# A new instruction order on all engines and another closing of the last two batches, in a one-core graph-convolution kernel

**Profile.** One profiled execution on the slowest core, in us unless ns is written; L12 is line 12 of the kernel. 1 busy time (PEld: TensorE's weight loads), 2 busy tenths in 40 slices (PEclk: granted clock), 3 DMA queues, 4 the chain that ended last, 5 costly groups with the idle time before them and its releaser, 6 DMA issues.

```text
span 470.5 us, 7952 instructions
## 1 busy us (share of the span) xinstructions
PE 451.5 (96%) x2078; PEld 353.0 (75%) x2078; DVE 422.9 (90%) x776; ACT 333.0 (71%) x561; POOL 206.7 (44%) x580
## 2 busy tenths in 40 slices
PE   6689899999999999999999999999999999999994
PEld 6367678787787878778787878878787877878883
DVE  6999989999999999999999999999999999878454
ACT  3588866868697786869688686869768586964540
POOL 0230624626454552635465372645446274544131
PEclk9799889999999999999999999999999999999998
DMA  8900026072452527253261616245260622122224
GB/s 313 411 19 2 1 91 229 40 265 94 169 191 91 185 101 254 84 220 137 100 256 65 235 56 265 92 153 204 89 259 8 267 91 102 79 89 91 90 91 182
DMA packets 18330, 67.75 MB, mean 144 GB/s; under 512 B 1408, under 2 KB 1792, under 8 KB 18304
## 3 DMA queue, kind: packets, MB, share of 16 engines
q1 hardware_dynamic: 18304, 67.44, 38.0%
HBM read 33.88 MB, written 33.55 MB: 143 GB/s over the span
## 4 chain that ended last, share of the span: by engine, by line
PE 86%; DVE 8%; issue 3%; DMA 1%; ACT 0%; POOL 0%; DVEq 0%; POOLq 0%
PE ps_main L982 72%; PE ps_fv L1070 11%; PE ps_top L1051 3%; DVE stats L680 3%; DVE h_lo L866 1%; DMA x_sb<-x_in 1%; PE ps_main L994 1%; DVE sim_rest L648 1%; DVE found L659 1%; DVE x_sb L758 1%; DVE r_lo L774 1%; DVE top L638 0%; DVE top L654 0%; DVE mv L687 0%; ACT sim L386 0%
## 5 line engine op out<-in xcount | busy, mean ns | idle before, releaser
L441 ACT ACTIVATE r_f<-ps_main,relu_bias 128x1024 f32<-128x1024 f32 x64 | 71.1, 1114 | 105.9 <-PE ps_main L982 70.6
L583 POOL TENSOR_TENSOR x_sb<-x_sb,delta 128x2 f32 x256 | 58.0, 267 | 88.7 <-DVE x_sb L758 63.5
L562 POOL TENSOR_TENSOR cols<-h_hi,h_lo 128x2 f32 x256 | 55.8, 258 | 72.0 <-DVE idx L665 64.2
L758 DVE SCALAR_TENSOR_TENSOR x_sb<-ps_main,bias,x_sb 128x1024 f32<-128x1024 f32 x63 | 80.6, 1279 | 7.1 <-PE ps_main L982 5.9
L408 ACT ACTIVATE h_f<-x_sb,neg_mr,rstd 128x1024 f32<-128x1024 f32 x64 | 78.8, 1233 | 8.6 <-DVE neg_mr L699 8.6
L535 POOL TENSOR_TENSOR h_lo<-h_f,h_hi 128x1024 fp32r<-128x1024 f32 x28 | 69.0, 2463 | 35.7 <-ACT h_hi L418 35.7
L774 DVE SCALAR_TENSOR_TENSOR r_lo<-r_f,r,r_hi 128x1024 fp32r<-128x1024 f32 x64 | 81.1, 1269 | 3.2 <-ACT r_hi L451 3.2
L680 DVE BATCH_NORM_STATS2 stats<-x_sb 128x6 f32<-128x512 f32 x128 | 81.5, 679 | 2.3 <-DMA x_sb<-x_in 2.3
L982 PE MATMUL ps_main<-h_hi,w_lo 128*128 128x512 f32 x256 | 82.7, 405 | 0.1
L982 PE MATMUL ps_main<-h_hi,w_hi 128*128 128x512 f32 x256 | 81.2, 399 | 0.0
L982 PE MATMUL ps_main<-r_hi,w_lo 128*128 128x512 f32 x252 | 79.2, 396 | 0.0
(11 more groups left out here) (69 smaller groups left out, 496.7 us busy)
## 6 DMA issues: line engine op xcount, KB each, us to landing
out<-x_sb SPq DMA_DIRECT2D x31, 1024.0 KB, 4.0
x_sb<-x_in SPq DMA_DIRECT2D x30, 1024.0 KB, 5.0
x_sb<-x_in SPq DMA_DIRECT2D x4, 512.0 KB, 5.3
out<-x_sb SPq DMA_DIRECT2D x1, 512.0 KB, 4.7
out<-x_sb SPq DMA_DIRECT2D x2, 256.0 KB, 4.8
w_t<-w_t_in SPq DMA_DIRECT2D x1, 256.0 KB, 8.4
ident<-ident_in SPq DMA_DIRECT2D x1, 64.0 KB, 16.1
bias<-b_in SPq DMA_DIRECT2D x2, 1.0 KB, 8.5
```

The costliest lines, as they stand in the source:

```text
L441: nc.scalar.activation(r_f[:, e, m], ps_main[:, m * N:(m + 1) * N], ACT.Relu, bias=relu_bias[:, g, m, e:e + 1], scale=1.0 / DEG ** 2, accu ...
L562: last = nc.gpsimd.tensor_tensor(cols[:, g, :, e, t:t + 1], h_hi[:, sl, :, bass.ds(v, 1)].bitcast(F32), h_lo[:, sl, :, bass.ds(v, 1)].bitc ...
L583: last = nc.gpsimd.tensor_tensor(x_sb[:, i, :, bass.ds(v, 1)], x_sb[:, i, :, bass.ds(v, 1)], delta[:, after, :, e, t:t + 1], ALU.subtract)
L758: nc.vector.scalar_tensor_tensor(out=part, in0=ps_main[:, m * N:(m + 1) * N], scalar=bias2[:, m:m + 1], in1=part, op0=ALU.add, op1=ALU.add ...
```

**Timings so far.**

| | before |
|---|---|
| time, median of 3 runs | 471.5 us (471.15 to 473.74) |
| time of the profiled execution | 472.48 us |
| its span in the profile | 470.5 us |
| TensorE (PE) busy | 451.5 us, 96% |
| VectorE (DVE) busy | 422.9 us, 90% |
| ScalarE (ACT) busy | 333.0 us, 71% |
| GpSimd (POOL) busy | 206.7 us, 44% |
| mean granted TensorE clock | 0.983 |

**Computes.**

```python
def _construct_adj(x, k):
    fv = x.mean(axis=1)
    nf = fv / jnp.linalg.norm(fv, axis=1, keepdims=True)
    sim = nf[:, :, None] * nf[:, None, :]
    _, idx = jax.lax.top_k(sim, kk + 1)
    idx = idx[..., 1:]
    adj = jnp.zeros((Bn, Nn, Nn), x.dtype).at[b_ix, r_ix, idx].set(1.0)
    adj = jnp.maximum(adj, jnp.swapaxes(adj, 1, 2))
    return adj.at[:, d, d].set(1.0)

def _gc(x, adj, W, b):
    deg = adj.sum(axis=2, keepdims=True)
    h = x @ W.T + b
    return jnp.einsum('bij,bjh->bih', adj / deg, h)

h = jnp.maximum(_layernorm(x, axis=-1), 0.0)
h1 = relu(_gc(swap(h), graph, adj, b1))
return x + swap(_gc(h1, graph, adj, b2))
```

**Patch.** VectorE, ScalarE and GpSimd get another order of work in `opening` and `pair`. In the opening GpSimd takes over two of the subtractions that make `h_lo` for batches 2 and 3. In each pair VectorE takes `out_half` of the earlier batch ahead of `sum_top`, the whole statistics of a batch ahead of the small vectors, and the indices' end (`top_clamp`) behind one `low_r` and a `fix`. The pairs now end at the last batch, and what follows stands in a `closing` on each engine. The last two batches are corrected on GpSimd ahead of their output, which VectorE then adds and SyncE stores by halves of the rows; the first half of the last product goes into the banks of the row sums (`ps_fv`), the second into the first two banks of `ps_main`. The flag for the general case is read two batches earlier. ScalarE's opening, left out below, is reordered in the same way: the first `norm_h` and `high_h` come ahead of the copy of the weights.

```diff
@@ -80,7 +80,7 @@
         with eng.Fori(0, TURNS) as turn:
             for k in range(LOOP0, LOOP0 + 8, 2):
                 pair(Step(k, turn))
-        for k in range(LOOP0 + 8 * TURNS, B + 2, 2):
+        for k in range(LOOP0 + 8 * TURNS, B, 2):
             pair(Step(k))
     with ExitStack() as ctx:
...
@@ -364,9 +364,12 @@
                     sp.wait_ge(x_stored[i], turn * 16 + 16)
                     sp.dma_start(x_sb[:, i], x_dram[bass.ds(turn * XS + (XS + i), 1)].rearrange("b p c n -> p (b c) n")
                                  ).then_inc(x_loaded[i], 16)
-            for i in range(XS - 1):
+            for i in range(XS - 2):
                 sp.wait_ge(q["fixed"], B - XS + i + 1)
                 sp.dma_start(out_dram[B - XS + i], x_sb[:, i]).then_inc(x_stored[i], 16)
+            for c in range(C):
+                sp.wait_ge(q["out_done"], C * (B - 2) + c + 1)
+                sp.dma_start(out_dram[B - 2][:, c], x_sb[:, XS - 2, c]).then_inc(x_stored[XS - 2], 16)
             sp.wait_ge(q["out_done"], C * B - 1)
             sp.dma_start(out_dram[B - 1][:, 0], x_sb[:, XS - 1, 0]).then_inc(x_stored[XS - 1], 16)
             for nh in range(NH):
...
@@ -456,21 +459,21 @@
                 norm_h(s, 3, 1)
                 high_h(s, 3, 0)
                 high_h(s, 3, 1)
+                count_positive(s, 0)
                 relu_half(s, 0, 0)
                 relu_half(s, 0, 1)
+                copy_sums(s, 2)
                 high_r(s, 0, 0)
+                relu_tops(s, 0)
                 high_r(s, 0, 1)
-                count_positive(s, 0)
-                copy_sums(s, 2)
-                relu_tops(s, 0)
-                relu_tops(s, 1)
                 relu_half(s, 1, 0)
                 high_r(s, 1, 0)
+                relu_tops(s, 1)
                 relu_half(s, 1, 1)
                 norm_h(s, 4, 0)
-                high_r(s, 1, 1)
                 norm_h(s, 4, 1)
                 high_h(s, 4, 0)
+                high_r(s, 1, 1)
                 high_h(s, 4, 1)
...
@@ -566,14 +569,12 @@
             def fix_tops(s, off):
-                if s.has(off, B) and not (isinstance(s.turn, int) and s.k + off == B - 1):
-                    fix_batch(s, off)
-
-            def fix_batch(s, off):
+                if not s.has(off, B):
+                    return
                 bb = s.k + off
                 i, e, after = bb % XS, bb % 2, (bb // 2 + 1) % 2
                 nodes = load_idx(e, bb // 2 % PAIRS)
-                last_batch = isinstance(s.turn, int) and bb == B - 1
+                last_batch = isinstance(s.turn, int) and bb >= B - 2
                 if last_batch:
                     hold("delta_ready", s.pair(off, C, C))
                 else:
@@ -584,9 +585,6 @@
                                                    delta[:, after, :, e, t:t + 1], ALU.subtract)
                 last.then_inc(q["last_fixed" if last_batch else "fixed"], 1)
-            def last_fix(s):
-                if isinstance(s.turn, int) and s.k == B:
-                    fix_batch(s, -1)
             def keep_flag(s, off):
                 if not s.has(off, B):
...
                 first_power(2)
                 pool.wait_ge(w_ready, 1)
                 nc.gpsimd.tensor_tensor(w_lo[:], w_t[:], w_hi[:].bitcast(F32), ALU.subtract).then_inc(w_ready, 1)
+                first_power(3)
+                pool.wait_ge(q["h_lo_pool"], 2)
+                low_h(two, 2, 0)
+                gather(one, 2)
+                low_h(two, 3, 1)
+                power(two, 4)
                 keep_flag(two, 0)
-                first_power(3)
-                gather(one, 2)
-                power(two, 4)
                 gather(two, 2)
-                pool.wait_ge(q["h_lo_pool"], 4)
+
+            def closing(s):
+                fix_tops(s, -2)
+                fix_tops(s, -1)
             opening()
             run_pairs(pool, pair)
+            closing(Step(B))
             general_pool(pool)
...
@@ -743,19 +747,22 @@
                 if not s.has(off, B):
                     return
                 part = x_sb[:, (s.k + off) % XS, m]
-                if isinstance(s.turn, int) and s.k + off == B - 1:
-                    dve.wait_ge(q["last_fixed"], 1)
-                    if m == C - 1:
+                half = ps_main[:, m * N:(m + 1) * N]
+                if isinstance(s.turn, int) and s.k + off >= B - 2:
+                    dve.wait_ge(q["last_fixed"], s.k + off - (B - 2) + 1)
+                    if s.k + off == B - 1 and m == 0:
+                        half = ps_fv[:]
+                    elif s.k + off == B - 1:
                         for nh in range(NH):
                             at = slice(nh * HALF, (nh + 1) * HALF)
                             dve.wait_ge(q["m2_half"], nh + 1)
                             nc.vector.scalar_tensor_tensor(
-                                out=part[:, at], in0=ps_main[:, m * N + nh * HALF:m * N + (nh + 1) * HALF],
+                                out=part[:, at], in0=ps_main[:, at],
                                 scalar=bias2[:, m:m + 1], in1=part[:, at], op0=ALU.add, op1=ALU.add
                                 ).then_inc(q["last_out"], 1)
                         return
                 dve.wait_ge(q["m2_done"], s.val(C, off, m + 1))
-                nc.vector.scalar_tensor_tensor(out=part, in0=ps_main[:, m * N:(m + 1) * N], scalar=bias2[:, m:m + 1],
+                nc.vector.scalar_tensor_tensor(out=part, in0=half, scalar=bias2[:, m:m + 1],
                                                in1=part, op0=ALU.add, op1=ALU.add).then_inc(q["out_done"], 1)
             def low_h(s, off, c):
...
@@ -864,7 +867,7 @@
                 dve.wait_ge(q["h_hi_ready"], C * b + c + 1)
                 nc.vector.tensor_tensor(h_lo[:, b, c], h_f[:, b, c], h_hi[:, b, c].bitcast(F32), ALU.subtract
-                                        ).then_inc(q["h_lo_vec" if c else "h_lo_pool"], 1)
+                                        ).then_inc(q["h_lo_pool" if c == b % 2 else "h_lo_vec"], 1)
             def opening():
...
@@ -872,103 +875,110 @@
                 bn(zero, 4, 1)
                 bn_end(zero, 4)
                 first_variance(0)
+                bn(zero, 5, 0)
                 first_shift(0)
-                bn(zero, 5, 0)
                 bn(zero, 5, 1)
                 bn_end(zero, 5)
+                first_variance(1)
                 first_low(0, 0)
-                first_variance(1)
                 first_high(0, 1)
+                first_shift(1)
                 bn(one, 4, 0)
-                first_shift(1)
+                bias_parts()
                 bn(one, 4, 1)
-                bias_parts()
                 first_low(0, 1)
                 bn_end(one, 4)
                 first_low(1, 0)
+                first_variance(2)
+                first_low(1, 1)
                 bn(one, 5, 0)
-                first_low(1, 1)
                 bn(one, 5, 1)
-                first_variance(2)
-                bn(two, 4, 0)
                 first_shift(2)
                 top_first(one, 2)
+                bn_end(one, 5)
                 top_drop(one, 2)
-                bn_end(one, 5)
+                first_variance(3)
                 top_rest(one, 2)
+                first_shift(3)
                 top_next(one, 2)
-                first_variance(3)
                 top_find(one, 2)
-                first_shift(3)
                 top_clamp(one, 2)
-                first_low(2, 1)
+                low_h(two, 2, 1)
+                bn(two, 4, 0)
+                low_h(two, 3, 0)
                 bn(two, 4, 1)
-                first_low(2, 0)
+                sum_top(two, 0)
                 bn(two, 5, 0)
-                sum_top(two, 0)
-                first_low(3, 1)
-                first_low(3, 0)
+                bn_end(two, 4)
                 small_vectors(two, 0)
                 bn(two, 5, 1)
-                bn_end(two, 4)
+                bn(two, 6, 0)
+                top_first(two, 2)
                 bn_end(two, 5)
-                top_first(two, 2)
+                top_drop(two, 2)
                 variance(two, 4)
-                top_drop(two, 2)
                 top_rest(two, 2)
+                low_r(two, 0, 0)
                 shift(two, 4)
-                low_r(two, 0, 0)
                 top_next(two, 2)
                 low_r(two, 0, 1)
                 top_find(two, 2)
                 top_clamp(two, 2)
+                low_r(two, 1, 0)
                 out_half(two, 0, 0)
-                bn(two, 6, 0)
-                low_r(two, 1, 0)
                 fix(two, 0)
                 fix(two, 1)
             def pair(s):
+                out_half(s, -2, 1)
                 sum_top(s, 0)
-                out_half(s, -2, 1)
+                bn(s, 4, 1)
+                bn_end(s, 4)
                 low_h(s, 2, 1)
                 low_h(s, 3, 0)
-                bn(s, 4, 1)
+                bn(s, 5, 0)
+                copy_delta(s, 0)
                 small_vectors(s, 0)
```

(87 more changed lines are left out.)

**Outcome.** The edit saved 1.6% of the run time.

| | before | after |
|---|---|---|
| time, median | 471.32 us (470.5 to 473.74) | 463.61 us (463.07 to 465.13) |
| ratio of the times | | 0.9841, 95% interval 0.981 to 0.9872 |
| profiled execution: time, span | 472.48 us, 470.5 us | 465.13 us, 463.1 us |
| last small product to the end of the span | 16.34 us | 13.48 us |

Windows of the kernel after, the stretches of the earlier trace rows: busy us (x instructions) of PE, PEld, DVE, ACT and POOL, then PEclk, DMA share and GB/s.

The account below looks back on a forecast made before the run. The prediction took TensorE to bound the kernel in its middle, leaving gains only in the opening and behind the last products: 471.5 - 2.5 (opening) - 1.5 (ending) = 467.5 us, between 464.5 and 471.5.

Parts of the forecast that it names:

- The middle is TensorE's, a new order can win nothing there: Middle of the kernel: TensorE is busy 50.00 of 50 us at full clock, so a new order there wins nothing.
- The feared other side: In each pair indices come about 1.4 us later; TensorE waits 0.5 us in 14 pairs, 7 us lost, 474.5 us; slower: 0.10.
- The sum comes 2.5 us earlier: Opening: VectorE's sum, awaited by TensorE, comes 2.5 us earlier through earlier indices and no hold-up behind the two corrections.
- Most of the slow clock stays: Opening, 52 to 60 us: TensorE's clock is 0.69 of full and mostly stays so; no gain counted beyond the 2.5 us.
- The ending gives 1.5 us: Behind the last products: last addition about 0.7 us earlier, last store, with less queued ahead, about 1.5 us earlier in all.

**Why the forecast was right in direction and too small.**

The forecast was 467.5 us, with 464.5 to 471.5 as range; the measured time is 463.61 us, a gain of 7.7 us instead of 3.8 to 4. The main cause is one stall of VectorE in the opening and what it set off on TensorE: in the kernel before, two writes of 128x8 were held for 2.57 us beside GpSimd's 2.35 us subtraction, the sum behind them came at 55.04 us, TensorE idled 2.29 us and then ran for some 6 us at half its clock. With nothing but the order of those writes and one low-part subtraction exchanged, the kernel before took 467.69 us instead of 471.62; with the stall put back by one move, the changed kernel took 470.24 instead of 463.61. The rest is the ending, and some 1 us that the other moves of the opening seem to give.

- **The middle is TensorE's, a new order can win nothing there: right.** From the second small product of the loop to the last one the traces show 368.69 us before and 368.63 after. The feared other side, 0.5 us of waiting in each of 14 pairs, did not come.
- **The sum comes 2.5 us earlier: right in size, half wrong in its reasons.** The forecast gave two reasons: indices that come 1.4 us earlier, and a sum no longer behind the corrections and their contention. Where only those writes were moved, the indices stayed where they were (47.67 for 47.77) and the sum came 2.1 us earlier, so the second reason carries most. In the kernel that differs from the changed one only in how batch 30 is corrected and stored, in an execution without a slow stretch from 30 to 60 us, the indices came 0.7 us earlier (47.04), half of what was forecast, and the small product at 52.54 for 55.36, 2.8 us earlier. The first reason was priced too high and the second had no price of its own, so that the total came out near 2.5 is in part luck.
- **Most of the slow clock stays: the step that failed.** The forecast saw a mean clock of 0.69 behind the gap and booked nothing for it. With the wait gone, the clock stays at 1.00, and the stretch from the small product to the row sums falls from 6.8 to 3.7 us: 3.1 us more. (With only the writes moved it is 4.1 us.) That the clock has a price of its own shows where TensorE was given useless matmuls for 2.5 us and all else left alone: 470.22 us, 1.4 us less by the medians, with the sum as late as ever. In its trace the row sums came 2.6 us earlier and the next small product only 2.0, as the useless work does not bring VectorE's small vectors forward; that not every execution of before pays the whole slow stretch would explain the rest, which is argued from their mean clocks. In the change the earlier sum and the full clock come together.
- **The ending gives 1.5 us: the mechanism was right, the size was off.** From the last small product to the end there were 16.34 us and are 13.48, 2.86 us less. The last addition comes 0.51 us earlier (0.7 forecast). The other 2.35 us lie behind it, where the forecast had 0.8: with batch 30 stored late, the last 2 MB go out without a gap, at 373 to 418 GB/s, and their end, not the last addition, sets the end. With batch 30 corrected behind its output and stored whole, and the rest as changed, the time was 465.91 us and the end came 15.54 us behind the last small product: 2.06 us back.
- **The sum.** 2.8 for the wait, 3.1 for the clock and 2.9 for the ending make 8.8 us from the profiled execution of before, 472.48: 463.7, where the changed kernel's median is 463.61. The median of before is lower than that execution, 471.32, so by the medians the gain is 7.7. Both causes put into the kernel before, with all pairs but the last in their old order, gave a ratio of 0.9853 (0.9828 to 0.9878) against 0.9841 (0.981 to 0.9872) for the whole change. In the traces that kernel's second small product of the loop came 1.1 us later than with the whole new opening (80.61 for 79.53), so the other moves of the opening seem to give some 1 us; in the loop itself they give nothing.

On the stall, the Trainium skill's page "SBUF — State Buffer" says in "Who interferes with whom" that VectorE and GpSimd have a pair of SBUF ports in common, held for a whole instruction by whichever issues first, and that on trn2 a `tensor_scalar` can want it, depending on its operands, while a `tensor_reduce` never does. This case's traces agree: the `tensor_scalar` writes took 2.57 us beside the subtraction and 0.36 to 0.43 apart from it, and the `tensor_reduce` of the sum took 0.17 us in the middle of one. That these ports are what blocked the writes is argued from that fit; the runs show that the blocking follows the overlap in time.

**What to carry to other kernels.**

Where an engine that is full has one idle gap, look at which small instruction of another engine took far longer than its kin just ahead of it, and what ran beside it: a gap of 2.3 us here came from 128x8 writes, and moving them by one instruction was worth 3.9 us. Price a gap on TensorE by the gap and by the half-clock stretch in the rows behind it, and expect both to go with it. At the end of a kernel, add up the bytes still to be stored when the last result is ready; if they take longer than the last store by itself, it is the store before the last that has to start earlier.

**What the runs showed of the hardware that had not been expected.**

- The blocking is whole, not in proportion: writes of 0.36 to 0.43 us took 2.57 to 2.62 us, ending with GpSimd's subtraction. It goes the other way too: GpSimd's last corrections, 16 small subtractions, took 4.29 us beside two low-part subtractions of VectorE and 3.23 us beside one; 8 of them apart from any took 1.25 us.
- The clock does not fall behind every gap. With 1.3 us idle ahead of the first small product of the opening, one execution (the changed kernel's profile) ran at half clock from 36 to 39 us, and another with the same gap (a kernel that differs only in how batch 30 is corrected and stored) at 1.00. The kernel before ranged from 470.14 to 473.85 us in 26 executions; five of them, with a mean granted clock of 0.988 or 0.989, lie at 470.1 to 470.4 us, where eight of ten executions lie once the gap is filled with useless matmuls. That those five had no slow stretch is argued from their mean clock, not shown.
